# Search's end and first attention in one block, ties to projections row tile by row tile

### What does this kernel compute?

```python
# x: (4, 512, 512), side: (4, 512, 1), cond: (4, 512)
adj = side * cond[:, None, :] * softmax(x) / sqrt(512)      # per batch 512 x 512
adj[diag] = -inf
x = x + (1.0 where adj is among its 5120 largest, first index wins a tie, else 0.0)

scale, shift = split(cond @ W_emb + b_emb)                  # small attention, 16 heads of 32
xn = rms_norm(x) * g_norm * (1 + scale) + shift
q, k, v = split(xn @ W_qkv)
q, k = rms_norm(q) * g_q, rms_norm(k) * g_k                 # per head
o = softmax(q k^T / sqrt(32)) v
x = x + o + o @ W_out

x = x + gru(cond, x)                                        # 512 steps, one after the other
x = x + dit_block(x, cond)                                  # 16 heads of 128, then an FFN
```

### What was edited?

`topk_phase` and `small_attention_phase` become one function, `first_phase`, with one block. Helper classes move ahead of it unchanged. The search itself, the heads and all that follows are as before. The stages from the ties to the projections are rewritten:

- ties: no count ahead and no GpSimd; the scan runs from 0 along each tile, its last column is the tile's count, TensorE sums the counts of the tiles before, and VectorE keeps a tie whose rank is at most what is still allowed;
- each row tile has its own square root (scale and bias inside the activation), norm on ScalarE, four turns into one bank, modulation in four activations of 128 columns on ScalarE, and split;
- a row tile's q and k are projected when that tile is ready; value projections come last; five banks rotate instead of six;
- the weight columns of the conditioning are spread between the row tiles' work, the gates' columns are added after q and k, and the last value projection waits for their copy;
- buffers are placed anew, and GpSimd's split loads its first three pieces ahead.

```diff
-def topk_phase(...)
-def small_attention_phase(nc, X, const, a, W, Wo, room, given, jobs):
+def first_phase(nc, X, const, x_in, side, cond, jobs, a, mod, room, given, dit_mod, gates_dram, spare, w_qkv, w_out, pool_jobs):
...
-            for t in range(TT):                                     # gpsimd
-                pool.wait_ge(ranked, t + 1)
-                r = rank[:, t % 2, :]
-                pool.tensor_tensor(eq[:, t, :], r[:, 1:D + 1], r[:, 0:D], ALU.subtract).then_inc(kept_found, 1)
...
+            def prefix(t):                                          # tensor
+                pe.wait_ge(ranked, t + 1)
+                mm = pe.matmul(pref[t], const["below"][:], ties[:, t:t + 1], start=True, stop=(t == 0))
+                for s in range(t):
+                    mm = pe.matmul(pref[t], const["ones32"][:], ties[:, s:s + 1], start=False, stop=(s == t - 1))
+                mm.then_inc(pref_ready, 1)
+            def turn_rows(t):
+                pe.wait_ge(xn_made, t + 1)
+                if t >= 2:
+                    pe.wait_ge(y_made, t - 1)
+                for k in range(KD):
+                    mm = pe.transpose(x_bank[t % 2][:, k * P:(k + 1) * P], xn[:, t, k * P:(k + 1) * P], const["ident"][:])
+                mm.then_inc(xn_turned, 1)
...
+            beside(BEFORE_TIES)
+            prefix(0)
+            prefix(1)
+            beside(3 * BETWEEN)
+            prefix(2)
+            turn_rows(0)
+            beside(BETWEEN)
+            prefix(3)
+            for t in range(TT):
+                project(QK * t)
+                if t + 1 < TT:
+                    turn_rows(t + 1)
+                project(QK * t + 1)
+                beside(BETWEEN if t + 1 < TT else len(CHUNKS) * KD * KD)
+            for n in range(first_v, len(projections)):
+                if n == len(projections) - 1:
+                    pe.wait_ge(gate_added, 2)
...
+                    pe.wait_ge(lo4_again, TT * 2)
+                    turn_qk(0)
+                project(n)
...
+            for t in range(TT - 1):                                 # scalar
+                row_squares(t)
+                norm_rows(t)
+                modulate(t)
+            square(0)
+            square(1)
+            row_squares(TT - 1)
+            root(0)
+            norm_rows(TT - 1)
+            modulate(TT - 1)
...
+            def rank_ties(t):                                       # vector
+                dve.tensor_scalar(eq[:, t, :], adj[:, t, :], thrf, None, ALU.is_equal).then_inc(tied, 1)
+                dve.wait_ge(tied, t + 1)
+                dve.tensor_tensor_scan(rank[:, t, :], eq[:, t, :], eq[:, t, :], 0.0, ALU.add, ALU.max).then_inc(ranked, 1)
+            def add_largest(t):
+                dve.wait_ge(pref_ready, t + 1)
+                dve.scalar_tensor_tensor(out=allowed[:, t:t + 1], in0=pref[t], scalar=-1.0, in1=want[:], op0=ALU.mult,
+                                         op1=ALU.add).then_inc(allowed_made, 1)
+                dve.scalar_tensor_tensor(out=X[:, t, :], in0=adj[:, t, :], scalar=thrf, in1=X[:, t, :],
+                                         op0=ALU.is_gt, op1=ALU.add).then_inc(largest_added, 1)
+                dve.wait_ge(allowed_made, t + 1)
+                dve.wait_ge(ranked, t + 1)
+                dve.scalar_tensor_tensor(out=eq[:, t, :], in0=rank[:, t, :], scalar=allowed[:, t:t + 1], in1=eq[:, t, :],
+                                         op0=ALU.is_le, op1=ALU.mult).then_inc(kept_found, 1)
+                dve.wait_ge(largest_added, t + 1)
+                dve.wait_ge(kept_found, t + 1)
+                dve.tensor_tensor(X[:, t, :], X[:, t, :], eq[:, t, :], ALU.add).then_inc(x_done, 1)
...
+            rank_ties(0)
+            rank_ties(1)
+            split.low(dve, len(split.pieces) - 1)
...
+            add_largest(0)
+            rank_ties(2)
+            row_factor(0)
+            add_largest(1)
+            rank_ties(3)
+            row_factor(1)
+            row_low(0)
+            add_largest(2)
+            row_low(1)
+            row_factor(2)
+            add_largest(3)
...
+            row_low(2)
+            mean_squares(0)
+            row_factor(3)
+            norm(0)
+            row_low(3)
```

More of the change, by code:

```diff
@@ L653, with __init__ @@
     CREDIT = 2
[L655 removed]
+    def __init__(self, m, S, PT, O, ident, scores, values, out, scale, room, lag=2):
         self.S, self.PT, self.O, self.ident = S, PT, O, ident
@@ L1061, in _ @@
                   .then_inc(cond_loaded, 16)
-            for j in range(len(split.pieces)):
-                split.load(sp, j)
+            sp.wait_ge(split.lo_done, len(split.pieces))
+            for j in range(pool_split.SLOTS):
+                pool_split.load(sp, j)
+            sp.wait_ge(gate_rows_made, 1)
+            sp.dma_start(gates_dram.rearrange("o e (f p) -> (o e f) p", p=P), gate_rows[0:2 * KD]).then_inc(gates_stored, 16)
+            for j in range(pool_split.SLOTS, len(pool_split.pieces)):
+                pool_split.load(sp, j)
@@ L1065, in _ @@
         @block.gpsimd
         def _(pool):
+            pool.memset(eps[:], NORM_EPS).then_inc(eps_made, 1)
+            for t in range(TT):
+                v = adj[:, t, t * P:(t + 1) * P]
+                pool.wait_ge(adj_done, t + 1)
+                pool.affine_select(out=v, in_=v, compare_op=ALU.not_equal, fill=-3.0e38, base=0, pattern=[[-1, P]],
+                                   channel_multiplier=1).then_inc(diag_done, 1)
+            pool.wait_ge(emb_params, 48)
+            for i in range(4):
+                pool.tensor_scalar(ada_shift[:, i], ada_b[:, CHUNKS[i] * KD:(CHUNKS[i] + 1) * KD],
+                                   1.0 if i in (SCALE1, SCALE2) else 0.0, XS, ALU.add, ALU.mult).then_inc(scales_ready, 1)
@@ new lines, in _, with beside, count @@
+            here = [i for i in range(len(CHUNKS)) if i not in ON_VECTOR]
+            columns = iter([(f, k) for f in range(2 * KD) for k in range(KD)]
+                           + [(i, f, k) for i in here for f in range(KD) for k in range(KD)])
+            def beside(most):
+                for c in itertools.islice(columns, most):
+                    (emb_column if len(c) == 2 else ada_column)(*c)
+            def count(mask, j, cs, first, last):
+                for c in cs:
+                    mm = pe.matmul(part[:, j:j + 1], mask[:, c * P:(c + 1) * P], const["ones16"][:, 0:1],
+                                   start=(c == first), stop=(c == last))
+                return mm
@@ new lines, in turn_qk @@
+            def turn_qk(h):
+                pe.wait_ge(q_copied, h + 1)
+                pe.wait_ge(k_copied, h + 1)
+                for i, src in enumerate((q4, k4)):
+                    for t in range(TT):
+                        mm = pe.transpose(q_bank[i][:, t * P:(t + 1) * P],
+                                          src[:, t, h, :, :].rearrange("p f d -> p (f d)"),
+                                          const["ident16"][:])
+                mm.then_inc(qk_turned, 1)
+            def prefix(t):
[4 more added lines that the diff above has]
+                mm.then_inc(pref_ready, 1)
@@ new lines, in _, with turn_first, current, beside @@
+            hs_first = 0
+            pe.wait_ge(sums_ready, 2)
+            def turn_first(t):
+                pe.wait_ge(vl_ready, min(t + 1, TT))
+            def current(h, t, u):
+                if t == 0:
+                    pe.wait_ge(q_copied, h + 2)
+                    pe.wait_ge(k_copied, h + 2)
+                hs.pe_scores(pe, h, t, u)
+            def beside(h, t, left):
+                if t == 1 and left:
+                    turn_qk(h + 1)
+            def turn(h, t, u):
+                if h == 0:
+                    turn_first(t)
+                hs.pe_turn(pe, t, u)
@@ new lines, in _ @@
+            hs.run(H, hs_first, current, turn,
+                   lambda h, t, u: hs.pe_values(pe, h, t, u, 0), beside)
+            for k in range(KD):
+                pe.wait_ge(hs.group_out, 2 * k + 4)
+                for t in range(TT):
+                    mm = pe.transpose(bank[k][:, t * P:(t + 1) * P], O[:, k, t * P:(t + 1) * P],
+                                      const["ident"][:])
+                mm.then_inc(o_turned, 1)
+            turn_constant(pe, const, y_bank[1], 34)
+            pe.wait_ge(ol_ready, KD)
@@ L1215, in _, with step, row_max @@
         @block.vector
         def _(dve):
+            n_dv = [0]
+            def step(ins):
+                ins.then_inc(dv, 1)
+                n_dv[0] += 1
+                dve.wait_ge(dv, n_dv[0])
+            for j in range(CUTS):
+                dve.memset(one_to_three[:, j:j + 1], float(j + 1))
+            dve.memset(above[:], 0.0)
+            step(dve.memset(want[:], float(TOPK)))
+            def row_max(t):
+                dve.wait_ge(x_loaded[t], 16)
+                dve.tensor_reduce(nmax[:, t:t + 1], X[:, t, :], AX.X, ALU.max, negate=True).then_inc(max_ready, 1)
@@ new lines, in narrow @@
```

(124 more changed lines are left out.)

979 lines of the change are left out of this document (357 added, 622 removed).

### What does the profiler show before the change?

One profiled execution on the slowest core, in us unless ns is written; L12 is line 12 of the kernel. 1 busy time (PEld: TensorE's weight loads), 2 busy tenths in 40 slices (PEclk: granted clock), 3 DMA queues, 4 the chain that ended last, 5 costly groups with the idle time before them and its releaser, 6 DMA issues.

```text
span 1792.9 us, 125064 instructions; the slowest of 8 cores (1787.5 to 1792.9 us)
## 1 busy us (share of the span) xinstructions
PE 1721.0 (96%) x53300; PEld 1572.9 (88%) x53300; DVE 1407.4 (79%) x8937; ACT 1143.2 (64%) x6523; POOL 105.0 (6%) x87
## 2 busy tenths in 40 slices
PE   3798889999999999999999999999999999999998
PEld 3765656999999999999999999999999999846667
DVE  6958973888888888888888888888777777857752
ACT  6538855667777777777766777776666666535533
POOL 1016900000000000000000000000000000030001
PEclk9999999999999999999999999999999999999999
DMA  8101200111111111111111211112500000004312
GB/s 262 51 28 54 64 13 14 48 59 48 59 54 53 59 48 59 49 58 59 48 59 48 59 54 53 59 48 70 201 1 1 1 1 1 1 24 142 95 35 73
DMA packets 62627, 99.17 MB, mean 55 GB/s; under 512 B 6120, under 2 KB 39152, under 8 KB 61808
## 3 DMA queue, kind: packets, MB, share of 16 engines
q1 hardware_dynamic: 62448, 97.38, 17.7%
HBM read 71.67 MB, written 25.69 MB: 54 GB/s over the span
## 4 chain that ended last, share of the span: by engine, by line
PE 83%; DVE 2%; ACT 1%; issue 0%; DVEq 0%
PE gru_banks L1590 35%; PE gru_banks L1601 34%; PE gru_banks L607 4%; PE gru_banks L609 4%; PE gru_banks L608 4%; PE gru_banks L1873 1%; PE gru_banks L835 1%; DVE dit_head_nmax L877 0%; DVE beside_room L2205 0%; PE gru_banks L614 0%; ACT x_room L856 0%; DVE dit_stats L2187 0%; DVE x_room L2264 0%; DVE x_room L887 0%; PE gru_banks L1341 0%
## 5 line engine op out<-in xcount | busy, mean ns | idle before, releaser
L1590 PE MATMUL gru_banks<-gru_state_parts,w_hh_room 128*128 128x32 f16 x24576 | 968.8, 177 | 2.2 <-DVE gru_state_parts L1749 1.3
L1601 PE MATMUL gru_banks<-gru_state_parts,w_hh_room 128*128 128x32 f16 x24576 | 923.8, 176 | 0.0
L1590 PEld LDWEIGHTS gru_banks<-gru_state_parts,w_hh_room 128*128 128x128 f16 x24576 | 805.5, 96 | 3.8 <-DVE gru_state_parts L1749 1.4
L1601 PEld LDWEIGHTS gru_banks<-gru_state_parts,w_hh_room 128*128 128x128 f16 x24576 | 796.6, 96 | 0.1
L1671 ACT ACTIVATE gru_banks<-gru_banks 128x2 f32<-128x2 f32 x512 | 80.5, 157 | 209.0 <-DVE gru_banks L1744 208.9
L1694 ACT ACTIVATE gru_hist_room<-gru_state 128x4 f32<-128x4 f32 x512 | 107.8, 211 | 158.4 <-DVE gru_state L1749 158.4
L1749 DVE TENSOR_TENSOR_SCAN gru_state_parts<-gru_banks,gru_keep_and_old 128x6 f16<-128x6 f32 x1024 | 173.7, 170 | 38.8 <-ACT gru_banks L1689 0.7
L1744 DVE TENSOR_TENSOR_SCAN gru_banks<-gru_given_gates,gru_banks 128x6 f32<-128x6 f32 x512 | 89.4, 175 | 124.7 <-PE gru_banks L1601 124.7
L1744 DVE TENSOR_TENSOR_SCAN gru_z_in<-gru_given_gates,gru_banks 128x6 f32<-128x6 f32 x1024 | 162.5, 159 | 0.1
L1749 DVE TENSOR_TENSOR_SCAN gru_state<-gru_banks,gru_keep_and_old 128x6 f32<-128x6 f32 x1024 | 157.6, 154 | 0.0
L1686 ACT ACTIVATE gru_z_gate<-gru_z_in 128x2 f32<-128x2 f32 x512 | 104.1, 203 | 16.6 <-DVE gru_z_in L1744 0.5
(11 more groups left out here) (318 smaller groups left out, 2591.8 us busy)
## 6 DMA issues: line engine op xcount, KB each, us to landing
gru_given_w<-in_L_cond_qkv_w SPq DMA_DIRECT2D x48, 256.0 KB, 3.1
w_qk_parts<-gru_parts_w SPq DMA_DIRECT2D x32, 256.0 KB, 2.1
gru_given_w<-in_L_cond_ffn_w SPq DMA_DIRECT2D x32, 256.0 KB, 3.1
w_parts<-gru_parts_w SPq DMA_DIRECT2D x32, 256.0 KB, 2.5
beside_room<-w_qk_parts SPq DMA_DIRECT2D x16, 512.0 KB, 4.8
w_v_parts<-gru_parts_w SPq DMA_DIRECT2D x16, 256.0 KB, 2.5
gru_given_w<-in_L_cond_out_w SPq DMA_DIRECT2D x16, 256.0 KB, 3.0
w_out_parts<-gru_parts_w SPq DMA_DIRECT2D x16, 256.0 KB, 2.5
```

The lines of the kernel that those rows point to most:

```text
L1590: mm = pe.matmul(columns[:, j, 0], w_hh[1][:, k, c:c + P], parts[:, par, 0, k, :, LAST].broadcast_to([P, COPIES]), start=opens, stop=False ...
L1601: mm = pe.matmul(columns[:, j, :, 0:COPIES // 2], w_hh[0][:, k, c:c + P], parts[:, par, :, k, :, LAST].broadcast_to([P, 2, COPIES // 2]), ...
```

### What were the times without the change?

| | before |
|---|---|
| median of 3 runs | 1793.29 us (1791.24 to 1853.12) |
| the profiled execution's own time | 1794.63 us |
| its span on the slowest core | 1792.9 us (cores 1787.5 to 1792.9) |
| PE busy | 1721.0 us, 96% |
| DVE busy | 1407.4 us, 79% |
| ACT busy | 1143.2 us, 64% |
| POOL busy | 105.0 us, 6% |
| chain of waits: the GRU's two matmul lines L1590 and L1601 | 35% and 34% |
| chain of waits: L607, L608, L609 | 4% each |

### What was predicted before the run?

Between threshold and first scores no engine was taken as full: three hand stages of four row tiles to each other. First projection 15 us earlier, half coming back, 7 us reaching the end: 1786 us, range 1779 to 1791.

### What happened to the run time?

Run time stayed within half a per cent, up by 0.43%.

The kernel became slower by 0.43%: the ratio to the kernel before is 1.0043, interval [1.0033, 1.0053], about 1792 us before and 1799.3 us after. The forecast was 1786 us. The medians of 12 runs, 1808.28 us before and 1800.42 us after, stand the other way only because some executions of both kernels (1823 us and more) had a whole die at a lower clock; every comparison and count here leaves such executions out.

A forecast was written before the change was run, and what follows sets the result against it.

The forecast's parts named there:

- The first projection then starts near 97 us, 15 us earlier.: Threshold to first projection: without block boundary, GpSimd's subtraction and waits for all four tiles, it starts near 97 us, not 111.96.
- Half of it comes back.: First projection to first scores: tiles 1 to 3 share ScalarE and VectorE with q and k, costing half the 15 us.
- The last value projection and the scores near 142 us.: After the last norm near 132.5 us: gate columns, about 1.2 us, and last value projection; first scores 7 us earlier.
- All 7 us reach the end.: From first scores to the kernel's end: same work, bound by its own chain, so the 7 us stay won.
- The way to slower, TensorE at the lower clock through the projections, 21 us.: Small attention's projections: short pieces keep TensorE at the lower clock, eight add 21 us, about 1807 us; no separate chance.
- The interleaving of row tiles and projections: From the ties to the projections: the waits for all four tiles go, part of the first projection's 15 us gain.

### Why was the prediction wrong?

The forecast was 1786 us, 7 us under the kernel before; the kernel took 1799.3 us, against about 1792. Roughly 7 us of the miss had arisen by the first scores of the small attention, about 3 us arose between them and the GRU, and the rest is a fall of the clock that the forecast didn't have at all.

**The main cause of the measured outcome.** In the changed kernel TensorE's granted clock fell to 0.81 for some 161 us in 15 of 28 pairs of neighbouring cores (low pairs), against 16 of 244 pairs in runs of the kernel before on three chips. Beside the changed kernel the kernel before took 1790.7 to 1793.3 us in its six compared runs, as it does without a low pair. In the profiled execution of the changed kernel the fall came in the dense projection of the GRU's inputs, a stage that the change doesn't touch, and stretched the way from the end of the transposes to the first GRU matmul from 31.8 to 37.1 us. Such a core took 1796.9 instead of 1790.6 us, and one pair in a run is enough, as the slowest core counts: six runs with a low pair took 1799.8 us in the mean, the one without took 1796.3. On another chip it was 1799.8 us in four runs and 1794.7 in the other four, where the kernel before took 1791.5 us without a low pair. So the falls are worth 3 to 5 of the 7.6 us by which the kernel became slower, by an estimate from few runs.

What brings the falls more often isn't settled. The merged block opens two lots of semaphores and clears each with a barrier at its end, and TensorE stands idle 2.53 us there instead of 1.74. Two copies of VectorE that lengthened the idle time of the kernel before to the same 2.53 us gave two runs with two and four low pairs, where 16 runs without them had none or one each. With one clear for all semaphores, 2.15 us, it was 8 of 40 pairs, against 1 of 88 for the kernel before beside it. This speaks for the idle time. But 20 matmuls of 128 columns, with which the idle time was 1.77 us, left 18 of 32 pairs low. Six full-width matmuls, with which it was 1.77 us too, gave 2 of 48 where the changed kernel beside it had 6 of 32, a difference that chance can give. And in one execution of the changed kernel one pair fell in the output projection, ahead of the idle time, and another at 715.8 us in the GRU. The chips differ as well: the same changed kernel had 15 of 28 low pairs on one and 6 of 32 on another. That the new stages of the block themselves bring a part of the falls isn't ruled out.

The Trainium skill, TensorE: Matmul & The Clock Gate, Part 1, tells of a peak-current limiter that takes a whole die to 13/16 of 2.4 GHz, 1.95 GHz, once a third core of it runs dense matmuls, and holds it while the load lasts. The level agrees with the 0.81 here, and so does the dense stage in which most of the traced falls set in. That a whole die falls doesn't agree, since cores 0 and 1 fell and cores 2 and 3 did not, and the 0.81 stayed into the GRU or even began there.

**A second cause, found in every run of the changed kernel.** Cores without such a fall took 1790.6 us instead of 1788.2 (1790.2 against 1788.0 on another chip), so even there the 7 us of gain were missing and 2.4 us were lost.

- *"The first projection then starts near 97 us, 15 us earlier."* The mechanism held, the size not: 12.3 us earlier, 18.4 us behind the threshold. The forecast's own terms add up to 16.4 us, which gives 97.7 us and not 97. TensorE had 18 weight columns and a tile's tie sums queued ahead of the first turn, which waited 4.3 us for them. The forecast summed VectorE's and ScalarE's work and left TensorE's queue out. With the first turns moved ahead, they started 4.1 us earlier; but all 24 columns still stood ahead of the projection, and it came 2.1 us later than without that step.
- *"Half of it comes back."* All of it came back. From first projection to first scores the forecast had 45 us, it took 49.1 against 36.7 before. Of these the q and k chain itself ended 37 us behind the first projection, forecast 35.5.
- *The last value projection and the scores near 142 us.* This is the step that failed: from the end of the last norm to the first scores the forecast had 9.5 us, it took 11.9. The last value projection waits for a copy of the gates' rows. The forecast counted that copy as small work of VectorE, but not that TensorE stands idle meanwhile: 3.28 us of wait, and behind it the projection at 1.2 GHz in 5.1 us instead of 2.6. With the gates in another bank and the wait gone, cores without a fall of the clock took 1786.0 us, 4.6 us less, and 2.5 us under the kernel before on that chip. So the wait cost more than the whole miss of this step.
- *"All 7 us reach the end."* This step failed too, and by more: what follows isn't the same. By the traces it took 0.6 us more in the heads (not tried further), 0.8 us by the longer idle time at the block's end, and 1.6 us in cores whose transposes behind it ran at 1.2 GHz (3.5 us for 16 against 1.94). And the fall of the clock, above, cost 3 to 5 us.
- *The way to slower, TensorE at the lower clock through the projections, 21 us.* It didn't come. They ran at full clock behind the first one, up to the last value projection. The loss by the clock came 150 us later, at a level that this rival didn't have in mind.
- The interleaving of row tiles and projections, which the forecast counted as gain, is one: with all row tiles put first and the projections together behind them, cores without a fall took 1798.9 us, 8.3 us more.

### What carries over to other kernels?

Ahead of summing the two engines of a chain, read the third's queue: weight columns that fill idle time are in the way when a chain's one short turn comes behind them. A wait for small work (a copy of 0.27 us) is as long as the queue in front of that work, here 3.28 us, and can cost TensorE the clock behind it too. When blocks are merged, count what is cleared at the end: two owners of semaphores meant two barriers. On eight cores compare the clock core by core before looking for a cause in the code, and look where in the kernel it fell, as a fall in the GRU cost nothing and one in a dense stage 5 us.

### What did the runs show of the hardware?

- A granted clock of 0.81 came to pairs of cores and held about 161 us. In cores 0 and 4 of the changed kernel it began at 271.1 and 271.5 us, 6.7 and 7.5 us behind the end of the transposes. It slowed matmuls of 512 columns (40 in 10 us instead of 48) but not the GRU's of 32 columns. There were short ones as well: in the profiled execution of the kernel before 5 to 15 us at the projections in six cores, and 6 to 15 us in the last layer in six.
- The end of the merged block, with two clears of semaphores and their barriers, kept TensorE idle 2.53 us where the kernel before had 1.74; one clear for all of them took 2.15 us, 0.38 us less than two.
- A float32 matmul with a single column leaves two records in the trace and takes TensorE 0.45 us (12 records in 2.70 us): 18 of them are 8 us of its queue.
